# The order of cell products and group sums on TensorE in the first pass of a graph network kernel

### What is the reference?

```python
def reference(x, src, dst, edge_type_2, W_data, b_data, W_control, b_control, W_self, b_self):
    h = relu(layernorm(x))
    msg = where(edge_type_2 == 0, h[src] @ W_data.T + b_data, h[src] @ W_control.T + b_control)
    x = x + relu(segment_sum(msg, dst) + h @ W_self.T + b_self)
    h = relu(layernorm(x))
    norm = rsqrt(deg)[src] * rsqrt(deg)[dst]
    t = h; total = h
    for _ in range(2):
        t = segment_sum(t[src] * norm, dst)
        total = total + t
    return x + total / 3
```

### Which lines change?

In a slot of the first pass TensorE's program has the slot's `make_cells` ahead of `sum_group` instead of behind it. The later passes and the other engines' programs are as they were.

```diff
                 for k in range(HOPS + 1):
                     for i in range(slots_of(k) + LAST):
-                        if i < slots_of(k):
-                            sum_group(first_of[k] + i)
                         if k == 0 and i < groups:
                             for quad in quads_of_slot(i):
                                 make_cells(quad)
-                        elif k and i < hop_groups:
+                        if i < slots_of(k):
+                            sum_group(first_of[k] + i)
+                        if k and i < hop_groups:
                             for j in steps_of_slot(i):
                                 dense_step(k, j)
```

### Where does the old version spend its time?

The page is one execution under the profiler, slowest core; times in us unless marked ns, Lnnn a source line. Parts: engine busy times, 40 slices in busy tenths (PEclk is TensorE's granted clock), DMA queues, the critical chain, the costliest instruction groups (busy, mean ns, idle before and its releaser), DMA issues.

```text
span 4425.3 us, 53716 instructions
## 1 busy us (share of the span) xinstructions
PE 3450.8 (78%) x20277; PEld 2351.6 (53%) x20277; DVE 1817.6 (41%) x3080; ACT 783.6 (18%) x1908; POOL 3251.2 (73%) x3452
## 2 busy tenths in 40 slices
PE   6446666666667666666659999999976999999996
PEld 4344444444444444444436666666654666666665
DVE  6324667666677666667621121122121111111111
ACT  4002333333333333333310000000000000000000
POOL 2677777777777777777767777777776777777776
PEclk9555666666666666666669999999987999999997
DMA  7323454444444444445476776766747666666663
GB/s 229 91 66 95 143 173 143 149 158 154 154 162 155 146 141 158 153 153 166 155 263 233 253 233 224 236 235 228 239 150 271 235 225 224 215 221 209 214 216 104
DMA packets 349931, 815.68 MB, mean 184 GB/s; under 512 B 64454, under 2 KB 261585, under 8 KB 318947
## 3 DMA queue, kind: packets, MB, share of 16 engines
q1 hardware_dynamic: 240483, 589.33, 37.4%
q0 software_dynamic: 108320, 222.45, 17.9%
q10 hardware_dynamic: 864, 0.39, 0.0%
HBM read 585.17 MB, written 226.75 MB: 183 GB/s over the span
## 4 chain that ended last, share of the span: by engine, by line
POOL 72%; issue 23%; PE 2%; DMA 1%; DVE 1%; SPq 0%; ACT 0%; POOLq 0%; DVEq 0%
POOL rows L709 72%; PE wide L869 1%; DMA big<-in_x 0%; PE sums_bank L904 0%; DMA rows<-hop_table,index 0%; POOL big L748 0%; DVE big L1062 0%; PE wide L1012 0%; PE turned_bank L861 0%; PE sums_bank L861 0%; SPq L513 0%; DMA hop_table<-scaled 0%; PE sums_bank L881 0%; PE wide L924 0%; PE turned_bank L931 0%
## 5 line engine op out<-in xcount | busy, mean ns | idle before, releaser
L709 POOL DMA_INDIRECT rows<-hop_table,index x1706 | 1629.4, 955 | 553.1 <-issue 519.0
L709 POOL DMA_INDIRECT rows<-typed_table,index x1661 | 1586.5, 955 | 581.2 <-issue 505.6
L904 PE MATMUL sums_bank<-hot,rows 128*128 128x80 f32 x6734 | 1096.1, 332 | 692.0 <-DMA rows<-typed_table,index 519.5
L1012 PE MATMUL wide<-big 128*128 128x384 bf16 x9408 | 1588.7, 330 | 26.4 <-DMA big<-parts 26.4
L904 PEld LDWEIGHTS sums_bank<-hot,rows 128*128 128x128 f32 x6734 | 1061.2, 246 | 757.4 <-issue 730.4
L1012 PEld LDWEIGHTS wide<-big 128*128 128x128 bf16 x9408 | 931.0, 100 | 628.0 <-DMA big<-parts 30.6
L1322 DVE TENSOR_TENSOR sums<-sums_bank,sums 128x80 f32 x422 | 100.8, 239 | 1841.3 <-PE sums_bank L904 1313.4
L833 ACT CAST big<-wide 128x392 bf16<-128x392 f32 x1536 | 621.3, 513 | 1150.1 <-PE wide L975 1150.1
L975 PE MATMUL wide<-big 128*128 128x392 bf16 x1536 | 541.1, 442 | 187.7 <-DVE big L1358 149.8
L1358 DVE TENSOR_TENSOR big<-count_up,big 128x1568 bf16<-128x1568 f32 x384 | 681.0, 1773 | 0.0
L975 PEld LDWEIGHTS wide<-big 128*128 128x128 bf16 x1536 | 144.2, 107 | 551.2 <-ACT big L833 270.6
(11 more groups left out here) (138 smaller groups left out, 879.5 us busy)
## 6 DMA issues: line engine op xcount, KB each, us to landing
big<-strips SPq DMA_DIRECT2D x192, 1568.0 KB
strips<-big SPq DMA_DIRECT2D x48, 3136.0 KB, 10.5
rows<-hop_table,index POOLq DMA_INDIRECT x1706
rows<-typed_table,index POOLq DMA_INDIRECT x1661
parts<-split SPq DMA_DIRECT2D x50, 384.0 KB, 8.0
big<-parts SPq DMA_DIRECT2D x14, 1344.0 KB, 14.4
hop_table<-scaled SPq DMA_DIRECT2D x50, 256.0 KB, 8.2
resid<-xin SPq DMA_DIRECT2D x50, 256.0 KB, 8.5
```

The source lines that it names most:

```text
L709: pool.indirect_dma_start(out=rows[:, o % RING, c, :], out_offset=None, in_=tables[k], in_offset=bass.IndirectOffsetOnAxis(ap=index[:, chu ...
L904: last = pe.matmul(sums_bank[:, bank, 0:columns], rows[:, slot, c, :], hots[:, c, :], start=(c == 0), stop=(c == size - 1))
L1012: last = pe.matmul(wide[:, nth % 4, 0:SPLITS * P], strip_ring[tile % 2][:, b, :], table_parts[:, b, :], start=(b == 0), stop=(b == real_bl ...
```

### What were the times without the change?

| what | value |
|---|---|
| median of 3 runs | 4423.8 us (4422.39 to 4427.36) |
| the profiled execution | 4427.08 us, its span 4425.3 us |
| busy share of the span | PE 78%, POOL 73%, DVE 41%, ACT 18% |
| chain that ended last | POOL 72%, issue 23%, PE 2% |
| DVE L1355, first one-hot tensor of a quad | 384 times, mean 676 ns |
| DVE L1358, second one-hot tensor of a quad | 384 times, mean 1773 ns |
| granted TensorE clock, 1000 to 1500 us | 0.65 of full speed |
| PE, one group's sum at 1253.91 us, behind unbroken work | 1.91 us (L904) and 0.46 us (L912) |
| PE, one group's sum at 1288.43 us, behind 10.13 us of idle time | 3.68 us (L904) and 0.69 us (L912) |

### What was predicted before the run?

GpSimd's gathers bounded the first pass before; a closed TensorE-VectorE chain would after. 4424 us plus 365 for slots and 130 for batches, less about 20 for the ring and 80 for the clock, gave 4815 us, between 4640 and 4910.

### Faster or slower?

The kernel now needs 9.5% more time.

| | before | changed |
|---|---|---|
| median | 4424.7 us (4421.52 to 4429.96, 8 runs) | 4847.8 us (4842.93 to 4850.38, 8 runs) |
| span of the profiled execution | 4425.3 us | 4850.0 us |

The ratio is 1.0954, 95% interval 1.0943 to 1.0966: 423 us slower.

The account below looks back on a forecast made before the run.

Parts of the forecast that it names:

- That GpSimd set the pace before: First pass of the kernel before: GpSimd's gathers set the pace, 1.25 us each, 10.0 us per group of eight.
- The length of a slot: First-pass slots with cells ahead of the sum: 12.0 us against 10.0 us for gathers, adding 365 us over 182 slots.
- The links: One slot's chain through VectorE and TensorE: addition, one-hot tensor and two quads 5.7 us, last quad's cells 1.6, sum 4.2.
- crossings between engines: Handovers between VectorE and TensorE in a slot's chain: estimated to add 0.3 us.
- The batches: Batch finish on VectorE plus shift of the sums: 6 us for each of about 22 batches, 130 us in all.
- The ring of four: Ring of gathered rows between GpSimd and TensorE: absorbs about 20 us once, taken off the time.
- The clock: TensorE's clock: mostly 1.2 GHz, but higher for part of the sums, so about 80 us was taken off.
- The forecast's figure for the higher clock: First-pass slots at the higher clock: sum 2.4 us, slot about 9.9 us, only batches costing, about 4520 us.
- The strongest rival: First pass: higher clock holds, ring of four absorbs batches, gathers set the pace, 4424 us; chance 0.04 for within 0.2%.

### Why was the prediction right, and where its terms were off?

The forecast was 4815 us, between 4640 and 4910; measured were 4847.8 us. The main cause of the measured outcome: with the cells ahead of the sum, each slot of the first pass became one closed chain through TensorE and VectorE (sum, addition, two quads, the last quad's cells, next sum) of 11.55 us, longer than the 10.14 us that a slot had when GpSimd's gathers set the pace. With TensorE's changed order kept and only VectorE's quads moved ahead of the addition, which opens this chain, the kernel took 4431.2 us against 4428.8 us of the kernel before (ratio 1.0009, 0.9999 to 1.0019).

**That GpSimd set the pace before, and no longer does: shown.** Two of eight gathers left out made the kernel before 404 us faster and left the changed one at 4850.3 us. What let the loss appear is that TensorE takes its matmuls in the order of the program. The Trainium skill, PSUM — Partial Sum Buffer, section "Engine vs sequencer instructions", says that matmuls start and complete in program order. The trace agrees: a sum began only when the slot's last cells were issued (1245.07, then 1246.45 us). The sums' wait for gathered rows, 519.5 us in all in the first pass before, fell to 111.0 us.

**The length of a slot: a little too long.** It was put at 12.0 us, third quads included, against 10.0 us for the gathers: 365 us in 182 slots (its own links come to 12.05 us, 373 us). Measured are 11.55 and 0.25 against 10.14: 182 x 1.66 = 302 us. The links were right: 5.7 us for the addition, a one-hot tensor and two quads, 1.6 for the last quad's cells and 4.2 for the sum. The estimated 0.3 us for crossings between engines came to 0.05, since the sum starts while the last cell drains. And a slot before was 10.14 us over the whole stretch, where 10.0 was taken.

**The batches: about right.** They were put at 6 us each, 130 us in all. The stretch of 2271 us less 182 x 11.55 = 2102 and less 20 third quads of 2.30 us, 46, leaves 123 us, 5.6 per batch (some 9 us of these 182 slots lie outside the stretch, which runs from the first quad to the last; with them it is 6.0). Some 4 us of them are the finish on VectorE (the 19 slots with a finish and two quads took 15.1 to 16.0 us, 15.6 in the median) and 1.6 the shift of the sums (13.17 us).

**The ring of four: the 20 us taken off for it did not appear.** It stood for the rows that GpSimd would have fetched ahead by the end of the cells. What follows the last quad took 2202.1 us after and 2202.5 before. GpSimd did run ahead, but the lead became waiting: the next pass gathers from a table that is written behind the last sums, and its first gather waited 22.60 us for that table before and 47.99 us after.

```profile
2254.76 0.94 POOL L709 DMA_INDIRECT rows<-hop_table,index  x1 [22.60 <-DMA hop_table<-scaled]
```
```profile
2682.31 0.94 POOL L709 DMA_INDIRECT rows<-hop_table,index  x1 [47.99 <-DMA hop_table<-scaled]
```

**The clock: the step that failed.** Some 80 us were taken off because the clock should be back at its higher level for part of the sums. It wasn't: the granted clock was 0.50 to 0.51 in every window from 300 to 2700 us, the level of 1.2 GHz, where the kernel before had 0.64 to 0.66 between 520 and 2000 us. TensorE was idle for 3.70 and 0.70 us in each round of 11.55 us and then worked without a break through the last quad's cells and the sum, from 1245.07 to 1250.62 in one round, and the clock stayed down. The Trainium skill, TensorE: Matmul & The Clock Gate, section "What's actually happening", says that throttled is the array's default state and that activity releases it. That the clock follows TensorE's activity is shown by the changed kernel with 32 added matmuls per slot in TensorE's idle time, whose products are overwritten: the granted clock rose to 0.92, the sum fell from 4.2 to 2.3 us, the round from 11.55 to 9.39 us and the kernel from 4848 to 4591 us. So at least 256 of the 423 us need the loop and the lower clock together. The forecast's figure for the higher clock was a slot of 9.9 us and 4520 us; the slot was shorter than that and the time longer. The likely reason, which no run isolates, is that batch work costs more in a closed loop than the little spare time of the plain slots gives back.

Together: 365 + 130 - 20 - 80 = 395 was forecast, and 302 + 123 = 425 is what the rows give for the measured 423 (the 123 is what the stretch leaves over, so this is a tally and not a test). The closed loop was as forecast, but that the sum lies closer than its terms is luck: a slot put 63 us too long stood against 80 us for the clock and 20 us for the ring that were taken off and did not appear.

The strongest rival, that clock and ring would together keep the gathers in front at 4424 us, fell on both: the clock did not hold, and with the clock held at 0.92 by added matmuls 163 us were left.

### What carries over to other kernels?

When two engines feed each other, draw the ring of waits for one round and add up its links: an order that leaves every engine's work the same can still close a ring that is longer than the engine that sets the pace. Here 2.3 us less in the ring (one quad of two moved behind the sum) was worth 374 us. If the order must stay, look on the other engine for work that doesn't need the ring's last link, and put it ahead of the wait: here VectorE's quads ahead of the addition brought the time back to 4431.2 us.

When such a ring leaves TensorE idle in each round, read the granted clock of a comparable stretch before pricing its links: here gaps of 4.4 us in 11.55 went with the lower level throughout. And compare the mean round, batch work included, with the pace, not the plain one: the loop of 9.25 us, with one quad of two behind the sum, lost 45 us to a pace of 10.14.

### What was not expected of the hardware?

Added work on TensorE made a kernel faster: 32 matmuls per slot (3.01 and 0.83 us of them) shortened a plain round by 2.16 us, with the granted clock at 0.92 in place of 0.51. And a round of 11.55 us with gaps of 3.70 and 0.70 us kept TensorE at 1.2 GHz without a rise for over 2,000 us, although it was busy 318.5 of 500 us in it. Longer unbroken work did not always bring the rise either: with one quad of two behind the sum TensorE worked from 1294.15 to 1301.22 without a gap, 7.07 us in a round of 9.25, and the granted clock from 1294.2 to 1301.2 us was 0.50.
